# DRAM rows laid side by side across the 16 DMA engines

## The edit

The host stores each input array with its rows in another order, and the kernel's access patterns for the DRAM side of all three loads and all 17 stores follow: partition 8e + s is now row 16s + e of the block in DRAM (e from 0 to 15, s from 0 to 7). The SBUF side is the same. On the host, the products are put back accordingly.

```diff
+def across_engines(rows):
+    return rows.rearrange("(s e) c -> e s c", s=8)
...
-            sp.dma_start(inputs_sb[:, 0:IN_HEAD], head[:, :]).then_inc(head_loaded, 16)
-            sp.dma_start(inputs_sb[:, IN_HEAD:IN_MIDDLE], middle[:, :]).then_inc(middle_loaded, 16)
-            sp.dma_start(inputs_sb[:, IN_MIDDLE:], far[:, :]).then_inc(far_loaded, 16)
+            sp.dma_start(inputs_sb[:, 0:IN_HEAD], across_engines(head)).then_inc(head_loaded, 16)
+            sp.dma_start(inputs_sb[:, IN_HEAD:IN_MIDDLE],
+                         across_engines(middle)).then_inc(middle_loaded, 16)
+            sp.dma_start(inputs_sb[:, IN_MIDDLE:], across_engines(far)).then_inc(far_loaded, 16)
...
                 place = out[a * P:z * P].rearrange("(p c) -> p c", p=P)
-                act.dma_start(place, products[:, a:z]).then_inc(stored, 16)
+                act.dma_start(across_engines(place), products[:, a:z]).then_inc(stored, 16)
...
         rows = np.concatenate([aw[:, 0], B_rows, aw[:, 1:].reshape(P, -1)], axis=1)
+        rows = rows.reshape(16, 8, IN_ALL).transpose(1, 0, 2).reshape(P, IN_ALL)
...
-            y[c, :, j, :, :, g0:g1] = (flat[a * P:z * P].reshape(2, ROWS, 2, g1 - g0, E)
+            by_partition = flat[a * P:z * P].reshape(8, 16, z - a).transpose(1, 0, 2)
+            y[c, :, j, :, :, g0:g1] = (by_partition.reshape(2, ROWS, 2, g1 - g0, E)
```

## What the kernel has to compute

```python
# inputs_A, inputs_B: (512, 32, 64) f32; W: (32, 64, 64) f32; E_ = 64
proj = jnp.einsum('bfe,fde->bfd', inputs_A, W)
B_, F_, E_ = inputs_A.shape
p = proj[:, :, None, :] * inputs_B[:, None, :, :]
return p.reshape(B_, F_ * F_, E_)
```

## Where the time went without the edit

| | us |
|---|---|
| median of 3 runs (lowest to highest) | 58.33 (58.33 to 58.43) |
| the profiled execution's own time | 58.75 |
| its span, on the slowest core (all cores) | 57.0 (56.4 to 57.0) |
| VectorE busy | 35.4 |
| TensorE busy | 6.8 |

### Profiler output for the unedited kernel

How to read it: one execution, slowest core, us unless ns; L and a number is a source line. 1 busy time by engine, 2 the same in 40 slices (tenths; PEclk the granted TensorE clock), 3 DMA queues, 4 the chain that set the end, 5 groups by cost and what they waited for, 6 DMA issues and landing times.

```text
span 57.0 us, 227 instructions; the slowest of 8 cores (56.4 to 57.0 us)
## 1 busy us (share of the span) xinstructions
PE 6.8 (12%) x80; PEld 6.2 (11%) x80; DVE 35.4 (62%) x17; POOL 1.7 (3%) x5
## 2 busy tenths in 40 slices
PE   0030060089980000000000000000000000000000
PEld 0020050089970000000000000000000000000000
DVE  0008089999999999999999999999910000000000
POOL 1000000900000000000000000000000000000000
DMA  0789988599999999999999999999999999999970
GB/s 0 215 254 225 243 312 335 233 385 437 403 357 334 362 380 334 374 351 357 339 345 345 368 357 362 368 339 351 362 322 374 368 351 368 345 339 345 362 276 6
DMA packets 2880, 18.35 MB, mean 322 GB/s; under 512 B 320, under 2 KB 320, under 8 KB 960
## 3 DMA queue, kind: packets, MB, share of 16 engines
q10 hardware_dynamic: 2448, 16.78, 82.3%
q1 hardware_dynamic: 432, 1.57, 10.3%
HBM read 1.57 MB, written 16.78 MB: 322 GB/s over the span
## 4 chain that ended last, share of the span: by engine, by line
DVE 56%; DMA 11%; DVEq 4%; SPq 1%; issue 0%
DVE products_sb L135 56%; DMA inputs_sb<-middle 11%; DVEq L50 4%; SPq L78 1%
## 5 line engine op out<-in xcount | busy, mean ns | idle before, releaser
L135 DVE TENSOR_TENSOR products_sb<-ps_proj,inputs_sb 128x2048 f32<-128x2048 f32 (+1 forms) x17 | 35.4, 2157 | 6.1 <-PE ps_proj L105 4.3
L121 PE MATMUL ps_proj<-inputs_sb,a_twice 64*128 64x64 f32 x48 | 5.4, 419 | 3.3 <-POOL a_twice L94 3.3
L121 PEld LDWEIGHTS ps_proj<-inputs_sb,a_twice 64*128 64x128 f32 x48 | 5.2, 328 | 3.5 <-POOL a_twice L94 3.5
L105 PE MATMUL ps_proj<-inputs_sb 64*64 64x64 f32 x32 | 1.4, 325 | 6.8 <-DMA inputs_sb<-head 3.7
L105 PEld LDWEIGHTS ps_proj<-inputs_sb 64*64 64x64 f32 x32 | 1.0, 213 | 7.0 <-DMA inputs_sb<-head 3.7
L94 POOL COPY a_twice<-inputs_sb 128x1536 f32<-128x1536 f32 x1 | 1.5, 1462 | 9.6 <-DMA inputs_sb<-far 9.6
L160 POOL MEMSET const-float32-0.0<- 128x1 f32 x1 | 0.1, 98 | 0.2 <-issue 0.2
L160 POOL MEMSET const-bfloat16-1.0<- 128x1 bf16 x1 | 0.1, 101 | 0.0
L160 POOL MEMSET const-uint8-127<- 128x1 uint8 x1 | 0.1, 101 | 0.0
L160 POOL MEMSET const-float32-1.0<- 128x1 f32 x1 | 0.1, 98 | 0.0
## 6 DMA issues: line engine op xcount, KB each, us to landing
products<-products_sb ACTq DMA_DIRECT2D x15, 1024.0 KB, 9.9
products<-products_sb ACTq DMA_DIRECT2D x2, 512.0 KB, 4.8
inputs_sb<-far SPq DMA_DIRECT2D x1, 768.0 KB, 8.4
inputs_sb<-middle SPq DMA_DIRECT2D x1, 448.0 KB, 6.1
inputs_sb<-head SPq DMA_DIRECT2D x1, 320.0 KB, 2.9
```

The costliest lines, as they stand in the source:

```text
L105: last = nc.tensor.matmul(ps_proj[half * ROWS:(half + 1) * ROWS, q, h, k * E:(k + 1) * E], aw[rows, 0:ROWS], aw[rows, ROWS:AW], start=True ...
L121: last = nc.tensor.matmul(ps_proj[:, q, h, k * E:(k + 1) * E], a_twice[rows, j - DOUBLED, :, :].rearrange("p o r -> p (o r)"), aw_sb[rows, ...
L135: nc.vector.tensor_tensor(products[:, a:z].rearrange("p (h g e) -> p h g e", h=2, e=E), proj.to_broadcast(shape), b.to_broadcast(shape), A ...
```

## Measured

New time over old: 1.060, so slower.

The change made the kernel slower: 61.98 us (61.66 to 62.77, 6 runs) against 58.41 us, a ratio of 1.060 with a 95% interval of 1.056 to 1.064. Timed again later, beside the kernels of the experiments, it took 62.61 us against 59.05 us, a ratio of 1.059 (1.052 to 1.065). Times of the kernel before differ by up to 0.9 us between the timings, so each experiment is compared with the kernel before that was timed beside it.

What follows compares the result with a forecast made beforehand. The prediction took byte movement as the bound: first store's start plus 16.78 MB divided by the rate, plus holes. From 58.33 us it took about 0.2 us of loading, stores unchanged, giving 58.1 us, range 57.0 to 59.0 us.

Steps and rivals of the forecast that it cites:

- compute is off the path once the stores are backlogged: VectorE has produced everything by 41.5 us while stores run on, so bytes moved, not products, set the end.
- the steady rate is a ceiling that the layout doesn't move: Stores past 20 us run at 348 to 357 GB/s, taken as a shared ceiling rather than conflicts between addresses.
- only DRAM addresses move, while bytes, row sizes, packet counts, queues and SBUF addresses stay: For all transfers, the change was said to alter only DRAM addresses, so only the loads and stores on the path might respond.
- the added dimension: The layout may add a dimension to each store's pattern; an issue of 338 ns hides behind a product of 2,281 ns.
- Stores: no change: The stores' rate looked like a shared ceiling past 20 us, so the new layout was put at no change for them.
- Loads: a tenth faster, 0.2 us gained: Loads at 247 GB/s from 4 to 8 us might gain a tenth; middle load 0.3 to 0.5 us sooner, about 0.2 us overall.
- The strongest way to the other side: Engines on adjacent rows meet in memory: 2% lower rate from 14 to 55 us, 0.8 us more; any slowdown over 0.2%: 0.31.

## Looking back

### Why the prediction was wrong

The prediction said 58.1 us, with a range of 57.0 to 59.0 us; the measured time is 61.98 us.

**The main cause.** The layout could only be had with access patterns of three dimensions on the DRAM side, and it is mainly this form that costs, not where the rows lie. With the same form but the rows in their old order (256 bytes of padding behind every 8 rows) the kernel took 62.22 us, the change 62.61 us and the kernel before 59.05 us on one chip: 3.2 of the 3.6 us. The remaining 0.4 us lie within the intervals, so a small price of the rows' places is not excluded.

**How it costs.** In the new form the first packets of 8 KB move at nearly half speed: the first 64 took 570 ns on average instead of 313, about half of them around 600, twice the 309 ns of an undisturbed one. The slow packets come once, where the new form begins. When only stores 4 to 17 had the new form, the kernel lost 1.0 us: the 8 KB packets of the third store took 312 and 330 ns, the first 64 packets of the fourth took 592 ns, and the fifth store was back at 330 to 340. When only the first 3 stores had it, the kernel lost 2.0 us, no less than the 1.7 us with all 17. A sum for the run with the stores alone in the new form comes near its loss: 256 packets of 4 KB, each 41 ns longer over 16 engines, are 0.66 us. Of the 8 KB packets the first three groups of 64 are 228, 70 and 19 ns longer, which makes 1.27 us over 16 engines, and the next three groups are 46, 76 and 7 ns shorter, which gives back 0.52 us. Together that is 1.4 us of the 1.7 measured.

One thing stays open: the packets of the first load (2.5 KB) were not longer in the new form, with a median of 102 ns in both kernels, while those of the second and third went from 140 to 205 and from 234 to 386 ns.

Point by point:

- *That compute is off the path once the stores are backlogged, and that the steady rate is a ceiling that the layout doesn't move* held: from 36 to 44 us the rate was 355 GB/s after and 348 before. Whether the ceiling is shared between cores was not tested.
- *That only DRAM addresses move, while bytes, row sizes, packet counts, queues and SBUF addresses stay* is the step that failed. What it listed did stay, but the pattern's form changed, and with it how long a packet takes. The prediction saw the added dimension and priced it only as an issue that VectorE's products hide, at nothing. The issue of a store went from 338 to 546 ns, still short beside a product of 2,281 ns; the price of the form was in the packets, which took 570 ns instead of 313.
- *Stores: no change* was right past 20 us and wrong ahead of it. From about 11 to 16 us the kernel before ran faster than its steady rate, at up to 437 GB/s in a slice. That stretch, not the ceiling, was there to be lost: with the stores alone changed, the kernel took 60.96 us against 59.27 us.
- *Loads: a tenth faster, 0.2 us gained* went the other way: with the loads alone changed the kernel took 60.55 us against 59.27 us, 1.3 us more. The first issue on SyncE grew from 0.37 to 0.62 us, and on the slowest core the middle load took 7.0 us from its issue instead of 6.1. On the mean of the cores its first packet began 0.37 us later than before (3.34 against 2.97 us), and its last ended 0.96 us later (7.43 against 6.47 us), so the late start is less than half of it. With the form alone the last one ended at 6.47 us, so the longer part seems to go with the rows' new places; what it costs in time was not measured by itself.
- *The strongest way to the other side* was adjacent rows meeting in the same part of memory, 2% of rate over the whole 41 us, 59.1 us. The direction was that of the result, the cause and the place weren't: the steady rate did not fall, and the form with the rows in their old order costs nearly as much.

### What to carry to other kernels

A layout change on the DRAM side that turns a two-dimensional DMA pattern into a three-dimensional one is also a change of how the transfer runs: look at the durations of single packets, and time the form alone (here padding kept it in three dimensions) before any theory of addresses. This DMA-bound kernel had two rates, that of its first stores and its steady one; a cost that doesn't show in the steady rate can still be lost at the start. Cutting three stores over all 128 partitions into halves of 64 cost 2.4 us here.

### What the runs showed of the hardware

- An 8 KB packet of a store took 309 ns undisturbed. Where stores of the three-dimensional form began, and where stores were cut at partition 64, many took about 600 ns, and the mean of the first 64 was 516 to 592 ns.
- The slow-down ended by itself: after two groups of 64 packets of the new form they were at 334 to 340 ns, with the same pattern in every store behind. One reading is that the engines drift out of step and then no longer want the same entrance at once; no run shows the drift itself.
- An issue of a store with a third dimension took 546 ns instead of 338, that of the first load 616 instead of 366.
